# A graph and attention stack in one kernel: the pair stage gets fixed PSUM places, and the sums of its heads are scaled by ScalarE and added by GpSimd

## Chip, cores and metric

One core of a Trainium2 chip runs the whole program. Its engines are PE (matmul, with its own queue of weight loads), DVE (VectorE), ACT (ScalarE), POOL (GpSimd) and SP (SyncE, which issues DMAs). The metric is the device time of one execution in microseconds; the median of three executions of the kernel before is 1133.26 us.

## The reference, cut to what matters

The program takes 625 nodes with 512 features and 10,000 edges. A first layer adds three graph convolutions with softmax over edges and a linear attention, then a mixture of experts; a second layer adds a graph attention with eight heads of 64 and another linear attention, then a mixture of experts. The change lies in the graph attention of the second layer:

```python
score = s_src + s_dst + einsum(diff, a_dif) + einsum(abs(diff), a_abs) + einsum(hr_src * hr_dst, a_prd)
alpha_t = leaky_relu(score, 0.2).T
m = segment_max(alpha_t, src)                 # the largest of each source node
ex = exp(alpha_t - m[src])
denom = segment_sum(ex, src)[src]
att = ex / (denom + 1e-16)
out = segment_sum(att[:, :, None] * h_e[:, dst], src)   # (625, 8 * 64)
x = x + out + linear_attention(xn)
x = x + experts(layernorm(x))
```

## The kernel before, in words

Earlier stages write, for each edge and head, the part of the score with the absolute difference into DRAM tables `pairs`, one row for each pair of source and destination, and the rest of the score is a product of two arrays, `lhsx` and `rhsx`, over 66 rows. The pair stage then treats the graph as a dense matrix: for each tile i of 125 source nodes (NT = 5) and each head h (H = 8) it makes 125 x 625 scores. That is one turn, g = 8 i + h, and there are 40.

The four other engines each run a written-out loop over g; semaphores alone hold them together, and each engine keeps the order of its own loop. In turn g:

- PE (loop at L990 and after): the pair product of head g into a PSUM slot (`halves_product`, L711, four instructions); five transposes of the weighted exponentials of head g - 4 (`turn`, L694, tile `exT`); the sums of head g - 5, five products 125x96 (L1014, ten instructions), which give 64 sums and, in column 64, the denominator. They lie in PSUM slot 3, four heads in each of two banks (`head_at`).
- DVE (L1866 and after): L1874 adds the table to the product, takes the smallest negated score of each row and empties the slot; L1881 and L1883 are the leaky ReLU of the row's extreme (one column) and of the scores; L1859 (`merge`) joins the two tables for the next tile's head. For six heads back (LAG + SUM_LAG), at the fourth and eighth head of a tile, it inverts the denominators (L1894, L1896), multiplies the sums by them into `otmp` (L1898, 256 columns) and adds them to x (L1902). At the eighth it goes on to the statistics of the row (`stats_of_x`: L1332, L1334, L1336), and three turns later to the normalised row (`normed_x`, L1344).
- ScalarE: copies the transposed head g - 4 from PSUM to `exTh` (L1051, three places), then the exponential of head g (L1302).
- GpSimd: multiplies the exponential by the count of edges (L677), and once a tile raises the variance to the power -1/2 (`rsqrt_ln`, L589).
- SP: loads the tables of tile i (`pt`, `stage`) as `merged` and the pair drains of earlier tiles allow; it is not touched.

The scores of six heads lie in `S` (SCORED = 6). PSUM's four slots of two banks are dealt by a planner, `PsumRing`: jobs are listed in PE's order, job k gets slot k modulo 3 in this stage, and a job waits until the jobs that last used its banks are emptied. The jobs alternate between a pair and an `exT`, so a pair product of turn g waits for the copy of head g - 6, and the transposes of head g - 4 wait for the drain of pair g - 1. After the stage follow the transposes of the normalised rows and the second experts.

Of the kernel before, what the change touches and what calls it, by code (L numbers as in the profile page):

```python
# [29 lines left out]
ALU = mybir.AluOpType  # L30
ACT = mybir.ActivationFunctionType
# [4 lines left out]
P = 125  # L36
# [18 lines left out]
GATES = [(0, NT - 1), (NT - 1, NT)]  # L55
TURNED_LAG = 1
SUM_LAG = 2
NORM_LAG = 3
LAG = 4
NO_EDGE = -1e30  # L60
LN_EPS = 1e-5
# [23 lines left out]


BESIDE_EDGES = ("kT", "qT", "v1", "kn", "ctx", "oT", "y1", "rT")

BESIDE_SUMS = ("pair", "exT")


KEYS = (1, 3, 5, 7)
QUERIES = (9, 11, 13, 15)
# [60 lines left out]
class PsumRing:  # L154
# [5 lines left out]
    def __init__(self, ps, filled, emptied):  # L160
        self.ps, self.filled_sem, self.emptied_sem = ps, filled, emptied
        self.psum = [ps[:, 1024 * s:1024 * (s + 1)] for s in range(self.SLOTS)]
        self.place, self.nth, count = {}, [], {"act": 0, "dve": 0}
        self.banks, self.before, last = [], [], {}
        for k, (name, who) in enumerate(psum_jobs()):
            count[who] += 1
            self.place[name] = k
            self.nth.append((who, count[who]))
            at = k % (2 if name[0] in BESIDE_EDGES else 3 if name[0] in BESIDE_SUMS else
                      self.SLOTS)  # L170
            banks = (5 + name[2] % 3,) if name[:2] == ("xnT", 0) else (2 * at, 2 * at + 1)
            self.banks.append(banks)
            self.before.append({last[b] for b in banks if b in last})
            last.update((b, k) for b in banks)
# [42 lines left out]
def build_gps(nc, a, out):  # L217
    with ExitStack() as ctx:
# [344 lines left out]
        def _(pool):  # L563
# [105 lines left out]
                    gather(g + GATHERS)  # L669
                scatter(g, 1)  # L670

            for g in range(NT * H + LAG + SUM_LAG):
                i, h = divmod(g, H)
                if i < NT:
                    pool.wait_ge(sig("pair_exp"), g + 1)
                    Sg = S[:, g % SCORED, :]
                    pool.tensor_tensor(Sg, Sg, counts[:, i, 0:N].bitcast(F32),  # L677
                                       ALU.mult).then_inc(sig("pair_weighted"), 1)
                if g >= LAG + SUM_LAG and (g - LAG - SUM_LAG) % H == H - 1:
                    rsqrt_ln()  # L680


        @block.tensor
        def _(pe):
# [310 lines left out]
            for g in range(NT * H + LAG + TURNED_LAG):  # L995
# [11 lines left out]
                if 0 <= i < NT:  # L1007
                    ring.wait_emptied(pe, ("exT", i, h))
                    if i and h % 4 == 0:
                        pe.wait_ge(sig("sums_used"), 2 * i - 1 + h // 4)  # L1010
                    at = head_at(h)
                    for k in range(NT):
                        v0 = (HD + 1) * (H * k + h)
                        last = mm(sums[0:P, at:at + WIDE],  # L1014
                                  exTh[:, (i * H + h) % TURNED, P * k:P * (k + 1)],
                                  hea[:, v0:v0 + WIDE], start=(k == 0), stop=(k == NT - 1),
                                  skip_group_check=True)
                    last.then_inc(sig("head_summed"), 1)
# [29 lines left out]
        def _(act):  # L1048
# [237 lines left out]
                if e - 1 in ROWS_TURNED:  # L1286
                    rows_turned(ROWS_TURNED.index(e - 1))

            for g in range(NT * H + LAG):
                if g >= LAG:  # L1290
                    i, h = divmod(g - LAG, H)
                    slot = ring.wait_filled(act, ("exT", i, h))
                    if g - LAG >= TURNED:
                        act.wait_ge(sig("head_summed"), g - LAG - TURNED + 1)
                    ring.emptied(copy(exTh[:, (g - LAG) % TURNED, :].rearrange("p (k n) -> p k n", k=NT),
                                      slot[0:P, 0:NT * 128].rearrange("p (k n) -> p k n", k=NT)
                                      [:, :, 0:P]), ("exT", i, h))
                i, h = divmod(g, H)
                if i < NT:
                    act.wait_ge(sig("bias_ready"), g + 1)  # L1300
                    Sg = S[:, g % SCORED, :]
                    act.activation(Sg, Sg, ACT.Exp, scale=-1.0,  # L1302
                                   bias=smax[:, 1, h:h + 1]).then_inc(sig("pair_exp"), 1)


            xn_turned(3)
# [15 lines left out]
        def _(v):  # L1322
# [541 lines left out]
            for g in range(NT * H + LAG + SUM_LAG + NORM_LAG):  # L1864
# [23 lines left out]
                if 0 <= j < NT and h % 4 == 3:  # L1888
# [1 line left out]
                    v.wait_ge(sig("head_summed"), j * H + h + 1)  # L1890
                    s4 = ring.psum[3][0:P, 512 * b:512 * b + HW]\
                        .rearrange("p (h e) -> p h e", h=4)
                    o, r = otmp[:, 256 * b:256 * (b + 1)], rden[:, 4 * b:4 * (b + 1)]
                    st.did(TS(r, s4[:, :, HD], 1e-16, None, ALU.add))  # L1894
                    st.wait()
                    st.did(v.reciprocal(r, r))  # L1896
                    st.wait()
                    TT(o.rearrange("p (h e) -> p h e", h=4), s4[:, :, 0:HD],  # L1898
                       r.unsqueeze(2).to_broadcast([P, 4, HD]), ALU.mult)\
                        .then_inc(sig("sums_used"), 1)  # L1900
                    v.wait_ge(sig("sums_used"), 2 * j + b + 1)
                    st.did(TT(x[:, j, 256 * b:256 * (b + 1)], x[:, j, 256 * b:256 * (b + 1)], o,  # L1902
                              ALU.add))
                    if b:
                        st.wait()
                        stats_of_x(j)
                j, left = divmod(g - LAG - SUM_LAG - NORM_LAG, H)
                if 0 <= j < NT and left == H - 1:
                    normed_x(j)
# [101 lines left out]
```

## Time and profile before

| | us |
|---|---|
| median of 3 executions | 1133.26 (1129.52 to 1134.56) |
| profiled execution: its own time | 1134.35 |
| its span, first to last instruction | 1132.5 |
| busy in the span: PE, DVE | 998.9, 779.5 |
| busy in the span: ACT, POOL | 328.7, 326.3 |
| mean granted TensorE clock | 0.928 |

The profile is one execution. A group of instructions is named by engine, source line and what it writes and reads. Busy shares are means over stages with different limits; what holds one stage is read from its windows, the waits inside it and the chain of waits. The clock is a share of 2.4 GHz and has two levels, 1.0 and 0.5.

### The profile page before, as it was taken

Reading aid. Unit: us, or ns where it says so; the run is one execution under the profiler, and the core shown is the slowest. Engines: PE = TensorE matmul, PEld = TensorE weight load, DVE = VectorE, ACT = ScalarE, POOL = GpSimd, SP = SyncE. Lnnn points to the kernel's source line nnn. Section 1 sums busy time; section 2 is a strip of 40 time slices with the busy share of each in tenths; the row PEclk is TensorE's granted clock in tenths of the full one; section 3 lists DMA queues with packets and bytes.
Section 4 is the critical chain, followed back from the end, with each engine's and each line's share of the span. In section 5 each row is a group of like instructions: output and inputs, shape, how many; then the busy total and the mean of one; then the engine's idle time right before and its main releaser. Section 6 shows DMA issues by size and latency. Waiting matters only on the chain.

```text
span 1132.5 us, 11946 instructions
## 1 busy us (share of the span) xinstructions
PE 998.9 (88%) x4204; PEld 663.3 (59%) x4204; DVE 779.5 (69%) x1345; ACT 328.7 (29%) x573; POOL 326.3 (29%) x301
## 2 busy tenths in 40 slices
PE   7999977999999989999887969999769739888998
PEld 6974776444484446644453437776556417777874
DVE  8997776443784667744544578998878568999843
ACT  5873543132402222022123112311214203333411
POOL 1008300000200002001000127777777613433400
PEclk9999967999999989999898989999979956788999
DMA  9998200202210213001130334333333294430101
GB/s 300 306 306 256 89 14 1 93 1 110 83 38 1 78 46 108 1 0 54 46 111 1 138 85 130 104 85 99 96 97 90 85 414 181 162 111 28 70 1 46
DMA packets 65314, 115.08 MB, mean 102 GB/s; under 512 B 11393, under 2 KB 43393, under 8 KB 63341
## 3 DMA queue, kind: packets, MB, share of 16 engines
q1 hardware_dynamic: 56301, 93.08, 24.1%
q0 software_dynamic: 8960, 21.31, 6.8%
q8 instruction: 32, 0.52, 0.2%
q14 instruction: 21, 0.17, 0.0%
HBM read 85.88 MB, written 28.49 MB: 101 GB/s over the span
## 4 chain that ended last, share of the span: by engine, by line
PE 45%; DVE 25%; POOL 13%; issue 8%; DMA 7%; ACT 1%; SPq 0%; DVEq 0%; POOLq 0%; ACTq 0%
PE ps L702 17%; PE ps L838 8%; POOL arena L646 6%; DMA pairs<-arena,pairi 5%; PE ps L711 5%; POOL pairs L656 4%; DVE arena L1523 4%; PE ps L694 4%; PE ps L745 3%; DVE arena L1874 3%; DMA arena<-pairs 2%; PE ps L1014 2%; PE ps L888 2%; PE ps L774 2%; PE ps L1039 2%
## 5 line engine op out<-in xcount | busy, mean ns | idle before, releaser
L702 PE MATMUL ps<-arena 128*125 128x512 f32 x400 | 181.0, 608 | 0.0
L589 POOL TENSOR_TENSOR small<-small 125x1 f32<-125x1 f32 x50 | 33.0, 659 | 438.8 <-DVE small L1336 438.8
L702 PEld LDWEIGHTS ps<-arena 128*125 128x125 f32 x400 | 75.8, 194 | 90.2 <-issue 90.2
L702 PE MATMUL ps<-arena,xnT 128*125 128x512 f32 x280 | 123.6, 598 | 5.0 <-DVE x L1787 4.2
L694 PE MATMUL ps<-ident,arena 125*128 125x125 f32 (+3 forms) x545 | 85.6, 299 | 43.2 <-DVE small L1874 14.6
L694 PEld LDWEIGHTS ps<-ident,arena 125*128 125x128 f32 (+3 forms) x545 | 74.9, 178 | 74.8 <-issue 38.7
L921 PE MATMUL ps<-ex_low,high 125*125 125x512 f32 x400 | 107.5, 416 | 0.0
L1194 ACT ACTIVATE arena<-ps,cols 128x125 f32<-128x125 f32 x120 | 43.2, 467 | 215.5 <-PE ps L694 215.5
L656 POOL DMA_INDIRECT pairs<-arena,pairi x80 | 89.6, 1121 | 25.5 <-issue 25.2
L702 PEld LDWEIGHTS ps<-arena,xnT 128*125 128x125 f32 x280 | 52.6, 190 | 69.1 <-issue 67.7
L711 PE MATMUL ps<-arena 66*125 66x313 f32 (+3 forms) x176 | 67.2, 514 | 24.6 <-DVE small L1874 18.3
L677 POOL TENSOR_TENSOR arena<-arena,counts 125x625 f32<-125x625 f32 x40 | 57.8, 1445 | 108.2 <-ACT arena L1302 108.2
L921 PEld LDWEIGHTS ps<-ex_low,high 125*125 125x125 f32 x400 | 74.4, 194 | 16.7 <-issue 0.5
L1051 ACT ACTIVATE arena<-ps 125x625 f32<-125x625 f32 (+4 forms) x79 | 49.3, 647 | 117.9 <-PE ps L694 109.2
L838 PE MATMUL ps<-arena 128*125 128x512 f32 x160 | 70.5, 593 | 1.7 <-DVE arena L1528 1.7
L745 PE MATMUL ps<-arena 125*125 125x314 f16 x400 | 56.9, 304 | 6.8 <-DVE arena L1379 5.5
L1302 ACT ACTIVATE arena<-arena,small 125x625 f32<-125x625 f32 x40 | 32.7, 817 | 102.9 <-DVE arena L1883 102.9
L1014 PE MATMUL ps<-arena 125*125 125x96 f32 x400 | 60.0, 308 | 0.0
L745 PEld LDWEIGHTS ps<-arena 125*125 125x125 f16 x400 | 54.7, 140 | 8.9 <-DVE arena L1379 7.0
L1584 DVE TENSOR_TENSOR x<-x,ps 125x512 f32<-125x512 f32 x30 | 20.5, 686 | 56.0 <-PE ps L702 24.4
L1874 DVE CUSTOM_DVE_ANT_0 arena<-ps,arena 125x625 f32<-125x625 f32 x40 | 51.4, 1286 | 10.1 <-PE ps L711 9.9
L1014 PEld LDWEIGHTS ps<-arena 125*125 125x125 f32 x400 | 58.0, 227 | 0.0
(211 smaller groups left out, 1717.5 us busy)
## 6 DMA issues: line engine op xcount, KB each, us to landing
pairs<-fill SPq DMA_DIRECT2D x10, 2500.0 KB, 22.2
arena<-pairs SPq DMA_DIRECT2D x5, 2500.0 KB, 12.5
arena<-pairs SPq DMA_DIRECT2D x10, 1250.0 KB, 5.7
arena<-in_mw SPq DMA_DIRECT2D x6, 2048.0 KB, 8.3
arena<-in_rows SPq DMA_DIRECT2D x16, 250.0 KB
arena<-in_qkv_w SPq DMA_DIRECT2D x1, 3072.0 KB
arena<-in_cw SPq DMA_DIRECT2D x3, 1024.0 KB, 5.1
arena<-in_w_qkvT SPq DMA_DIRECT2D x1, 3072.0 KB
```

The costliest lines, as they stand in the source:

```text
L646: pool.indirect_dma_start(out=rows[:, g % GATHERS, :], out_offset=None, in_=table, in_offset=bass.IndirectOffsetOnAxis(ap=ends[:, 2 * g:2 ...
L656: pool.indirect_dma_start(out=pairs[n], out_offset=bass.IndirectOffsetOnAxis(ap=pairi[:, t:t + 1], axis=0), in_=sc[:, t % SCORES, :], in_o ...
L677: pool.tensor_tensor(Sg, Sg, counts[:, i, 0:N].bitcast(F32), ALU.mult).then_inc(sig("pair_weighted"), 1)
L694: last = pe.transpose(slot[0:n, at:at + rows], src, ident[0:rows, 0:rows])
L702: last = mm(slot[0:m, lo:hi], lhsT_of(k), rhs_of(k)[:, lo:hi], start=(k == 0), stop=(k == ks - 1))
L711: last = mm(slot[0:m, at + lo:at + hi], lhsT_of(k), rhs_of(k)[:, lo:hi], start=(k == 0), stop=(k == ks - 1))
L745: last = mm(ps[0:P, 512 * i:512 * i + HALF], one_hot[:, k, 0, P * i:P * (i + 1)], one_hot[:, k, 1, 0:HALF], start=False, stop=False, skip_ ...
L838: last = mm(slot[0:P, lo:lo + 512], nodes(hT, i)(k), w1[:, k, lo:lo + 512], start=(k == 0), stop=(k == KC - 1))
L921: last = mm(product_at[0:P, at:at + D], hotsT[e % 2][:, i, :], part[:, i, :], start=(part is hr_high and i == 0), stop=(part is hr_low and ...
L1014: last = mm(sums[0:P, at:at + WIDE], exTh[:, (i * H + h) % TURNED, P * k:P * (k + 1)], hea[:, v0:v0 + WIDE], start=(k == 0), stop=(k == NT ...
L1051: return act.activation(dst, src, ACT.Copy)
L1874: ring.emptied(v.tensor_tensor_reduce(Sg, slot[0:P, across_banks(N)], p3[:, :, h], -1.0, 3e38, ALU.add, ALU.min, smax[:, 0, h:h + 1]), ("p ...
```

## The change

The two PSUM kinds get fixed places: pairs alternate between slots 0 and 1, `exT` has slot 2. DVE keeps the inversion of the denominators; ScalarE multiplies the sums, head by head, in the same turn (its loop runs two turns longer for that); GpSimd adds them to x. GpSimd's weighting of head g waits in addition for the merge of the next turn (in the last tile, for the next head's leaky ReLU). PE makes one more product a head, into an unused part of the sums' bank, which nothing reads. The statistics come two turns later; NORM_LAG, counted from the same turn, grows from 3 to 4.

```diff
-NORM_LAG = 3
+STATS_LAG = 2
+NORM_LAG = 4
@@ PsumRing
-            at = k % (2 if name[0] in BESIDE_EDGES else 3 if name[0] in BESIDE_SUMS else
-                      self.SLOTS)
+            if name[0] == "pair":
+                at = name[2] % 2
+            elif name[0] == "exT":
+                at = 2
+            else:
+                at = k % (2 if name[0] in BESIDE_EDGES else self.SLOTS)
@@ GpSimd, in each turn
                     pool.wait_ge(sig("pair_exp"), g + 1)
+                    if (g + 1) // H + 1 < NT:
+                        pool.wait_ge(sig("merged"), H + g + 2)
+                    elif g + 1 < NT * H:
+                        pool.wait_ge(sig("bias_ready"), g + 2)
                     Sg = S[:, g % SCORED, :]
                     pool.tensor_tensor(Sg, Sg, counts[:, i, 0:N].bitcast(F32),
                                        ALU.mult).then_inc(sig("pair_weighted"), 1)
-                if g >= LAG + SUM_LAG and (g - LAG - SUM_LAG) % H == H - 1:
+                j, left = divmod(g - LAG - SUM_LAG - STATS_LAG, H)
+                if 0 <= j < NT and left == H - 1:
                     rsqrt_ln()
+                j, h = divmod(g - LAG - SUM_LAG, H)
+                if 0 <= j < NT and h % 4 == 3:
+                    b = h // 4
+                    pool.wait_ge(sig("sums_used"), 2 * j + b + 1)
+                    half = slice(256 * b, 256 * (b + 1))
+                    pool.tensor_tensor(x[:, j, half], x[:, j, half], otmp[:, half], ALU.add)\
+                        .then_inc(sig("heads_added"), 1)
@@ PE, before the sums of each head
-                    at = head_at(h)
+                    at, spare = head_at(h), 512 * (h // 4) + HW
+                    mm(sums[0:P, spare:spare + 128], ident[0:P, 0:P], hea[:, 0:128], start=True,
+                       stop=True, skip_group_check=True)
@@ ScalarE, at the end of each turn
+                j, h = divmod(g - LAG - SUM_LAG, H)
+                if 0 <= j < NT and h % 4 == 3:
+                    b = h // 4
+                    act.wait_ge(sig("sums_inverted"), 2 * j + b + 1)
+                    if j:
+                        act.wait_ge(sig("heads_added"), 2 * (j - 1) + b + 1)
+                    for n in range(4):
+                        at = 512 * b + WIDE * n
+                        last = act.activation(otmp[:, HD * (4 * b + n):HD * (4 * b + n + 1)],
+                                              ring.psum[3][0:P, at:at + HD], ACT.Copy,
+                                              scale=rden[:, 4 * b + n:4 * b + n + 1])
+                    last.then_inc(sig("sums_used"), 1)
@@ DVE
-                    o, r = otmp[:, 256 * b:256 * (b + 1)], rden[:, 4 * b:4 * (b + 1)]
+                    r = rden[:, 4 * b:4 * (b + 1)]
+                    if j:
+                        v.wait_ge(sig("sums_used"), 2 * (j - 1) + b + 1)
                     st.did(TS(r, s4[:, :, HD], 1e-16, None, ALU.add))
                     st.wait()
-                    st.did(v.reciprocal(r, r))
-                    st.wait()
-                    TT(o.rearrange("p (h e) -> p h e", h=4), s4[:, :, 0:HD],
-                       r.unsqueeze(2).to_broadcast([P, 4, HD]), ALU.mult)\
-                        .then_inc(sig("sums_used"), 1)
-                    v.wait_ge(sig("sums_used"), 2 * j + b + 1)
-                    st.did(TT(x[:, j, 256 * b:256 * (b + 1)], x[:, j, 256 * b:256 * (b + 1)], o,
-                              ALU.add))
-                    if b:
-                        st.wait()
-                        stats_of_x(j)
+                    v.reciprocal(r, r).then_inc(sig("sums_inverted"), 1)
+                j, left = divmod(g - LAG - SUM_LAG - STATS_LAG, H)
+                if 0 <= j < NT and left == H - 1:
+                    v.wait_ge(sig("heads_added"), 2 * (j + 1))
+                    stats_of_x(j)
```

## Rows read from the trace of the kernel before

**Rows 1.** The chain of waits, 900 to 1132 us, shares by line.
```profile
by line: PE ps L711 16.0%; DVE arena L1874 14.5%; DMA arena<-pairs 8.9%; PE ps L1014 8.8%; PE ps L1039 7.4%; issue 7.0%; DVE arena L1883 6.8%; PE ps L694 6.7%; DVE arena L1859 6.6%; DVE small L1881 3.7%; PE ps L1041 1.9%; DVE x L1902 1.8%; 
```

**Rows 2.** Windows: us, busy time of PE, PEld, DVE, ACT, POOL, clock, DMA, GB/s.
```profile
926.90:952.70 25.80, 21.65 (x73) 16.91 (x74) 20.85 (x36) 8.26 (x11) 9.88 (x7) 0.52 0.45 168
952.70:1040.40 87.70, 76.76 (x443) 64.71 (x441) 83.04 (x150) 32.85 (x46) 33.57 (x26) 0.84 0.34 130
1040.40:1068.20 27.80, 25.19 (x152) 21.71 (x151) 24.84 (x46) 10.93 (x16) 12.41 (x9) 0.87 0.29 100
```

**Rows 3.** Timeline, PE at full clock: start, length, line, write and read.
```profile
1055.43 1.24 PE L711 MATMUL ps<-arena 66*125 66x312 f32 x4
...
1056.51 0.71 PE L694 MATMUL ps<-ident,arena 125*125 125x125 f32 x5
...
1058.12 1.24 PE L711 MATMUL ps<-arena 66*125 66x312 f32 x4
```

**Rows 4.** Groups by line, 919.8 to 1072 us: busy us, mean ns, idle before.
```profile
L1881 DVE SCALAR_TENSOR_TENSOR small<-small 125x1 f32<-125x1 f32 x40 | 14.5, 362 | 1.4
L1902 DVE TENSOR_TENSOR x<-x,arena 125x256 f32<-125x256 f32 x8 | 7.7, 967 | 0.3
L1898 DVE TENSOR_TENSOR arena<-ps,small 125x256 f32<-125x256 f32 x8 | 3.4, 424 | 0.3
```

**Rows 5.** Timeline, DVE's turns 18 to 22 and one weighting by GpSimd.
```profile
991.57 1.27 DVE L1874 CUSTOM_DVE_ANT_0 arena<-ps,arena 125x625 f32<-125x625 f32 x1
...
992.88 0.16 DVE L1881 SCALAR_TENSOR_TENSOR small<-small 125x1 f32<-125x1 f32 x1
...
994.40 1.29 DVE L1874 CUSTOM_DVE_ANT_0 arena<-ps,arena 125x625 f32<-125x625 f32 x1
...
994.69 1.52 POOL L677 TENSOR_TENSOR arena<-arena,counts 125x625 f32<-125x625 f32 x1 [3.33 <-ACT arena L1302]
...
997.59 1.28 DVE L1874 CUSTOM_DVE_ANT_0 arena<-ps,arena 125x625 f32<-125x625 f32 x1
...
1000.77 1.28 DVE L1874 CUSTOM_DVE_ANT_0 arena<-ps,arena 125x625 f32<-125x625 f32 x1
...
1006.68 1.27 DVE L1874 CUSTOM_DVE_ANT_0 arena<-ps,arena 125x625 f32<-125x625 f32 x1
```

**Rows 6.** Timeline, PE after the end of a tile: idle before in brackets.
```profile
1008.10 0.78 PE L694 MATMUL ps<-ident,arena 125*125 125x125 f32 x5 [2.97 <-DVE small L1874]
...
1009.91 2.34 PE L711 MATMUL ps<-arena 66*125 66x312 f32 x4
...
1015.15 2.34 PE L711 MATMUL ps<-arena 66*125 66x312 f32 x4
```

**Rows 7.** Waits, 952.7 to 1040.4 us: total us, times, longest.
```profile
DVE arena L1874 <- PE ps L711: 4.3, 3, 1.6
```

**Rows 8.** Timeline, a weighting by GpSimd beside DVE in the last tile.
```profile
1055.22 1.51 POOL L677 TENSOR_TENSOR arena<-arena,counts 125x625 f32<-125x625 f32 x1 [1.92 <-ACT arena L1302]
...
1055.53 1.22 DVE L1881 SCALAR_TENSOR_TENSOR small<-small 125x1 f32<-125x1 f32 x1
```

**Rows 9.** Groups by line and form: GpSimd 600 to 700 us, ScalarE whole span.
```profile
L634 POOL TENSOR_TENSOR ex_low<-arena,ex_low 125x512 fp32r<-125x512 f32 x5 | 5.9, 1184 | 31.8 <-ACT ex_low L1229 31.8
...
L1180 ACT ACTIVATE arena<-ps,cols 128x125 f32<-128x125 f32 x20 | 7.5, 454 | 11.0 <-PE ps L694 11.0
...
L1051 ACT ACTIVATE arena<-ps 73x125 f32<-73x125 f32 x5 | 1.3, 262 | 0.0
```

**Rows 10.** GpSimd's L589, whole span: ns shortest, median, longest.
```profile
L589 POOL TENSOR_TENSOR small<-small x50: 537/548/1047, 10.8 to 1081.2; 125x1 f32<-125x1 f32 x50
```

**Rows 11.** A window of products 125x128 and neighbours (columns as in rows 2).
```profile
831.00:836.00 5.00, 5.00 (x41) 4.90 (x41) 3.61 (x6) 0.00 (x0) 3.94 (x4) 0.89 0.38 93
```

**Rows 12.** Timeline, end of the stage: the last L1874 and last L1894.
```profile
1068.23 1.30 DVE L1874 CUSTOM_DVE_ANT_0 arena<-ps,arena 125x625 f32<-125x625 f32 x1
...
1078.71 0.16 DVE L1894 TENSOR_SCALAR small<-ps 125x4 f32<-125x4 f32 x1 [4.71 <-PE ps L1014]
```

More of the change, by code:

```diff
@@ L87 @@
 BESIDE_EDGES = ("kT", "qT", "v1", "kn", "ctx", "oT", "y1", "rT")
-BESIDE_SUMS = ("pair", "exT")
 KEYS = (1, 3, 5, 7)
@@ L670, in _ @@
                 scatter(g, 1)
-            for g in range(NT * H + LAG + SUM_LAG):
+            for g in range(NT * H + LAG + SUM_LAG + STATS_LAG):
                 i, h = divmod(g, H)
@@ L1287, in _ @@
                     rows_turned(ROWS_TURNED.index(e - 1))
-            for g in range(NT * H + LAG):
-                if g >= LAG:
+            for g in range(NT * H + LAG + SUM_LAG):
+                if LAG <= g < NT * H + LAG:
                     i, h = divmod(g - LAG, H)
```

## The prediction

> **What bounds the kernel now.** I read the chain of waits first, over the last fifth of the span. PE's L711, L694 and L1014 and DVE's L1874, L1883 and L1859 share it [rows 1]: the pair stage (five node tiles of eight heads, 40 turns) has two limits that take turns. Its windows come next [rows 2]. In turns 1 to 8 (926.9 to 952.7 us) PE mostly ran at half clock; turns 8 to 31 took 87.7 us with DVE busy 95% and the clock at 0.84; turns 31 to 39 took 27.8 us.
>
> The timeline gives PE's turn at full clock: pair product, then transposes and sums until the next pair product, 1055.43 to 1058.12, so 2.69 us, 1.08 of them the pair [rows 3]. At half clock the same turn takes 5.24 (1009.91 to 1015.15) [rows 6]. DVE's turn is 2.83 us (991.57 to 994.40) or 3.19 (994.40 to 997.59) [rows 5]. The two differ in the tiny L1881: 0.16 us in the short turn [rows 5], 0.36 on average [rows 4], and 1.22 in a turn where GpSimd's L677 was running, ending with it [rows 8]. L1902 does the same: 0.97 mean [rows 4]. So a DVE turn is 2.83 + 0.20 = 3.03 on average: at full clock DVE is the bound, at half clock PE. The turn that ends a tile takes 5.91 (1000.77 to 1006.68) [rows 5]; PE meanwhile idles 3.0 us, because its transposes stand behind DVE's drain in the PSUM ring (1008.10) [rows 6], and right after that comes its long turn. For that DVE waited for PE's product three times, 4.3 us in all, the first at the very edge of the stretch [rows 7].
>
> **The change, part by part.** All differences are against the profiled execution: 1134.35 us, span 1132.5, which is 1.1 above the median of 1133.26.
>
> 1. Scaling and adding leave DVE. L1898 (0.42) and L1902 (0.97) go [rows 4], 1.39 for each half tile. Turns 8 to 31 hold six: -8.3 us. The inversion stays. They lie on DVE's path, so they count in full; next late is what follows.
>
> 2. GpSimd gets the add. Its position matters: in the GpSimd loop it stands behind the weighting of its turn, which now waits for the merge of the next turn. That weighting takes 1.5 [rows 5] and fills the one part of DVE's turn (L1874 and the read of its accumulator, 1.3 us) in which DVE was not stopped. The add therefore falls on L1881 and L1883. The trace has no 125x256 add; GpSimd needs 1.18 for 125x512 [rows 9] and 0.55 for one column [rows 10], so 0.87 halfway; I take 0.9, with 0 (it slips under idle DVE) and 1.18 as bounds. Five adds in turns 8 to 31: +4.5. The rstd power, 0.55 [rows 10], moves behind a weighting too, where before it ran under L1874: two times, +1.1.
>
> What the rows say of this meeting, the Trainium skill states as a rule (SBUF — State Buffer, section "SBUF: two separate sides"): the port pair that VectorE and GpSimd share is locked whole for an instruction. Perfetto Trace Analysis, section "Optimizing Scalar/DVE Operations", says offloading between the two "might not help". This trace agrees with the lock (L1881 held for 1.22 instead of 0.16). By these pages the adds cost their whole length, as in the sum; without a lock rival B's time would hold.
>
> 3. The later weighting. It started 0.29 us after L1874 (994.40, 994.69 [rows 5]) and would start right behind the merge, about 0.13 after. It reaches less far into L1881: 0.1 of the 0.20 saved per turn, 23 turns: -2.3. Bounds 0 and 0.20. Behind the waiting weighting stand only the rstd power and the add; who needs it, PE's transposes four turns on, has two turns in hand.
>
> 4. PSUM places. Before, transposes g-4 waited for the drain of pair g-1 and then sums and pair g+1 followed: 2.69 us to the next pair, 5.24 when cold. Now pair g+1 itself follows that drain, 1.08 (2.13 cold), and transposes and sums come behind it. PE works the same amount, but its lead over DVE grows by the transposes and sums, 1.6 warm and 3.1 cold. A half-clock stretch of some 7 to 10 us then costs DVE about 0.5 where it cost the second and third wait of [rows 7] (2.8 us): -1.8. Bounds: 0 saved, all saved. One new wait: the single exT place makes transposes g-3 wait for ScalarE's copy of g-4, which stands behind the exponential of turn g-1. By the timeline that wait ends some 2 us before a pair gets late.
>
> 5. The spare product, two instructions of 128 columns a turn. Nearest row: 41 instructions of that form and its neighbours fill 5.00 us at 0.89 clock [rows 11], 0.12 each, so 0.25 warm; bounds 0.2 and 0.5 (cold). PE's turn becomes 2.94, beside DVE's 2.83 + 0.10 = 2.93. Its cover, DVE, is just as long, so what does not align costs: I put 0.05 on 30 turns, +1.5.
>
> 6. Scaling on ScalarE: four instructions of 125x64 from PSUM. Nearest: 0.26 for a 73x125 copy, 0.45 for 128x125 with a per-partition scale [rows 9]; I take 0.33 each, 1.3 us a half. ScalarE is busy under 40% [rows 2], so it is hidden in the middle (it delays one copy, item 4's slack of 2 us holds it) and bare only at the end.
>
> 7. Row statistics two turns later: unchanged work, 5.91 - 3.05 - 1.75 = 1.1 us, split from the sums' turn, so DVE's longest turn is about 2.93 + 0.9 + 1.1 = 4.9 instead of 5.9 and PE idles 2.0 instead of 3.0 (1.75: L1898 and L1902, and 0.36 for the inversion, two instructions of L1894's 0.16 [rows 12] with their steps). Three of them lay in turns 8 to 31, now two: -1.1, given back later.
>
> **Sum.** Turns 8 to 31: -8.3 + 4.5 + 1.1 - 2.3 - 1.8 - 1.1 = -7.9. Turns 31 to 39: DVE has no merges, so without a meeting its turn is well under 2.8 and PE's 2.94 sets the pace and hides every extra: 8 x 2.94 + 1 left from the turn before = 24.5 against 27.8, -3.3. Turns 1 to 8, half clock: spare +0.4 on three turns against the larger lead and, if fuller PE work lifts the clock earlier, up to three turns at 2.9 instead of 4.5: between -3.4 and +1.3, I take -1.5. Item 5: +1.5. Tail: the drain from L1874 of turn 39 to L1894 was 10.5 us [rows 12]; five turns of transposes and sums (1.6 each), five spares and one more of sums (1.1) give 10.4, and the first waits 0.3 for ScalarE: +0.2; then scaling and adding, 1.3 + 0.9 against 0.42 for L1898 and the same for an L1902 that meets nobody, +1.4. In all -7.9 - 3.3 - 1.5 + 1.5 + 1.6 = -9.6: 1134.35 - 9.6 = 1124.8, given as 1125.
>
> **Rivals.** (B) The adds find room, since DVE gives PE's waits as gaps: another -5, and -2 of item 5: 1118. For: at half clock DVE waits 1 to 2 us a turn. Against: at full clock there is no gap of 0.9. (C) The clock falls after each tile as before (idle of 2.0 and, two turns on, 1.5) and the lead is eaten within one cold turn of 5.24 + 0.5, so each of four falls costs 2.3: 1125 + 9 = 1134. For: right after 2.97 of idle comes a turn of 5.24 [rows 6]. Against: item 4's order. (D) The other side: ScalarE becomes the link. PE's transposes wait for a copy that stands behind an exponential and four scalings; at 0.45 each they take 1.8, over the slack once DVE's own extras have used it, and PE loses 1.2 at ten halves; with the colder clock behind it 1125 + 12 + 4 = 1141. It decides when copy and scaling together end later than 2 us after their transposes. Against: ScalarE's 40%. A special case of C: the spare product lifts no clock and only costs its 0.25 to 0.5.
>
> **Numbers.** Forecast 55% (own range 1118 to 1131), B 12%, C 21%, D 12%. The range of eight in ten is 1114 to 1137: the ends of the add (0 and 1.18), of item 3 and of turns 1 to 8 are in it, D is left out. About 0.5% (5.7 us) is what can be told from no change: faster takes four fifths of the forecast and B, 56%; same the rest of it and most of C, 31%; slower D and the edge of C, 13%.
>
> **What would show it.** Right: no L1898 or L1902; turns 8 to 31 in about 80 us; turns 31 to 39 in 24.5, each near 2.9 with DVE waiting for PE; GpSimd's add just behind L677 and a long L1881 or L1883 beside it, twice a tile; L1881's mean near 0.25 elsewhere; waits of DVE for L711 under 3 us up to turn 31; PE idle of about 2 once a tile. Wrong: L1881 short beside the add (item 2); many idle stretches of PE ended by ScalarE's L1051 (D); more half clock than before and DVE waiting for pairs (C); the clock up before 948 us would favour the low end.

## The result, and the profile after

The changed kernel takes 1116.26 us (median of four, 1111.55 to 1118.98) against 1133.38 for the one before: a ratio of 0.985, interval 0.9807 to 0.9893. In a second comparison on another occasion it was 1115.52 (1114.3 to 1116.45), ratio 0.9873, interval 0.9804 to 0.9943. It is faster by about 1.4%, on the side that was forecast and inside the stated range (1114 to 1137), but 9 us below the forecast of 1125. The 17 us of the first comparison are the high end: on that second occasion the kernel before had a median of 1128.78 over 25 executions, and the difference was 13.

The profiled execution has a span of 1115.9 us, 16.6 less than before. Line numbers have moved: L1874 is now L1902, L1881 is L1909, L1883 is L1911, L1859 is L1887, L677 is L683, L711 is L725, L694 is L708, L1014 is L1030; the spare product is L1026, ScalarE's scaling L1328, GpSimd's add L693. These are the windows of turns 1 to 8, 8 to 31 and 31 to 39, with the columns of [rows 2] (busy time of PE, PEld, DVE, ACT and POOL, then the clock):

```profile
923.96:947.47 23.51, 21.56 (x84) 16.88 (x85) 20.55 (x36) 8.16 (x11) 8.62 (x6) 0.60 0.45 178
947.47:1025.70 78.23, 70.61 (x492) 59.53 (x491) 77.09 (x135) 37.80 (x71) 41.98 (x30) 1.00 0.39 148
1025.70:1049.81 24.11, 23.27 (x163) 19.88 (x163) 22.76 (x42) 12.84 (x25) 15.97 (x12) 1.00 0.32 114
```

Before, the last two stretches took 87.7 and 27.8 us at clocks of 0.84 and 0.87 [rows 2]. Now the clock is 1.00 in both: it does not fall again in the stage once it has risen in turn 6. The chain of waits over the last fifth fits that: DVE's share of the stage is up and PE's is down [rows 1].

```profile
by line: DVE arena L1902 17.3%; PE ps L725 11.6%; DVE arena L1887 11.3%; DVE arena L1911 9.6%; DMA arena<-pairs 9.5%; PE ps L1055 8.0%; PE ps L1030 6.3%; issue 5.4%; PE ps L708 5.0%; DVE small L1909 2.2%; PE ps L1057 2.0%; DVE xn L1372 1.9%
```

The windows also split the gain of turns 8 to 31. DVE was busy for 77.09 us where it was 83.04, -6.0, and idle for 1.1 where it was 4.7, -3.5.

The groups of the stage (919 to 1062 us) that are new or answer to [rows 4]:

```profile
L1909 DVE SCALAR_TENSOR_TENSOR small<-small 125x1 f32<-125x1 f32 x39 | 11.2, 288 | 1.3
L693 POOL TENSOR_TENSOR x<-x,arena 125x256 f32<-125x256 f32 x9 | 11.0, 1225 | 0.8 <-ACT arena L1328 0.8
L1328 ACT ACTIVATE arena<-ps,small 125x64 f32<-125x64 f32 x40 | 9.3, 314 | 3.4 <-DVE small L1926 3.4
L1372 DVE TENSOR_SCALAR xn<-x,small 125x512 f32<-125x512 f32 x4 | 5.5, 1380 | 1.8 <-POOL small L591 1.8
```

L1898 and L1902 of before are gone from DVE. L1909 still takes 0.29 on average, not 0.16. The new burden is L1372, which normalises a row: 1.38 us on average where 0.54 is its own length, and 1.73 in both of its places between turns 8 and 31.

By stretches, against the profiled execution of before:

| stretch | before | after | difference | forecast |
|---|---|---|---|---|
| turns 1 to 8 | 25.8 | 23.5 | -2.3 | -1.5 |
| turns 8 to 31 | 87.7 | 78.2 | -9.5 | -7.9, and +1.5 of item 5 |
| turns 31 to 39 | 27.8 | 24.1 | -3.7 | -3.3 |
| turn 39 to the experts' first product | 14.65 | 16.14 | +1.5 | +1.6 |
| all of the stage | | | -14.0 | -9.6 |
| start of the stage (first L1874 or L1902) | 919.79 | 916.91 | -2.9 | none |

The start of the stage lay between 913.9 and 919.9 us in the profiles of all kernels below, those made from before (913.9 to 919.9) and those made from after (914.4 to 917.8) alike, and no instruction ahead of it was changed. The 2.9 us are scatter of single executions.

The first row of the table is scatter too, as far as can be told: the stretch took 21.3 us in after's second profile, and 21.2 and 26.2 in the two profiles of one and the same kernel (a_no_spare, below). The kernel before has one profile of its stage, so its 25.8 has no second measure. Of the 9 us below the forecast, the stage explains 4.4, the start 2.9, and 1.5 is the profiled execution (1117.8) lying above the median.

### The profile page after: what moved, and what is told of

It is laid out like the page before. It is cut to its first block, busy times and chain, and to the rows that moved or that the text cites. A ratio compares the mean times of both kernels' runs of the same rounds, so it can differ in the third digit from the quotient of the medians.

```text
span 1115.9 us, 12191 instructions
## 1 busy us (share of the span) xinstructions
PE 990.6 (89%) x4284; PEld 655.8 (59%) x4284; DVE 770.2 (69%) x1325; ACT 337.0 (30%) x613; POOL 337.1 (30%) x311
## 4 chain that ended last, share of the span: by engine, by line
PE 44%; DVE 26%; POOL 13%; issue 8%; DMA 7%; ACT 1%; SPq 0%; POOLq 0%; DVEq 0%; ACTq 0%
PE ps L716 17%; PE ps L852 8%; POOL arena L648 6%; DMA pairs<-arena,pairi 5%; DVE arena L1551 4%; POOL pairs L658 4%; PE ps L725 4%; PE ps L708 3%; DVE arena L1902 3%; PE ps L759 3%; DVE arena L1887 2%; DVE arena L1911 2%; DMA arena<-pairs 2%; PE ps L902 2%; PE ps L788 2%
## 5 line engine op out<-in xcount | busy, mean ns | idle before, releaser
L708 PE MATMUL ps<-ident,arena 125*128 125x125 f32 (+3 forms) x545 | 79.7, 285 | 36.7 <-ACT arena L1067 8.5
L708 PEld LDWEIGHTS ps<-ident,arena 125*128 125x128 f32 (+3 forms) x545 | 69.0, 165 | 67.8 <-issue 22.8
L658 POOL DMA_INDIRECT pairs<-arena,pairi x80 | 86.5, 1082 | 25.5 <-issue 25.5
L725 PE MATMUL ps<-arena 66*125 66x313 f32 (+3 forms) x176 | 61.7, 476 | 24.7 <-DVE small L1902 17.1
L683 POOL TENSOR_TENSOR arena<-arena,counts 125x625 f32<-125x625 f32 x40 | 57.4, 1437 | 86.3 <-ACT arena L1318 73.5
L1067 ACT ACTIVATE arena<-ps 125x625 f32<-125x625 f32 (+4 forms) x79 | 49.5, 649 | 98.0 <-PE ps L708 91.1
L1839 DVE TENSOR_REDUCE arena<-arena 125x8 f32<-125x512 f32 x80 | 54.6, 683 | 2.4 <-DMA pairs<-arena,pairi 1.0
L725 PEld LDWEIGHTS ps<-arena 66*125 66x125 f32 (+1 forms) x176 | 32.9, 206 | 36.8 <-DVE small L1902 19.5
L1902 DVE CUSTOM_DVE_ANT_0 arena<-ps,arena 125x625 f32<-125x625 f32 x40 | 51.6, 1290 | 3.5 <-PE ps L725 3.4
```

The lines of the kernel that those rows point to most:

```text
L658: pool.indirect_dma_start(out=pairs[n], out_offset=bass.IndirectOffsetOnAxis(ap=pairi[:, t:t + 1], axis=0), in_=sc[:, t % SCORES, :], in_o ...
L683: pool.tensor_tensor(Sg, Sg, counts[:, i, 0:N].bitcast(F32), ALU.mult).then_inc(sig("pair_weighted"), 1)
L708: last = pe.transpose(slot[0:n, at:at + rows], src, ident[0:rows, 0:rows])
L725: last = mm(slot[0:m, at + lo:at + hi], lhsT_of(k), rhs_of(k)[:, lo:hi], start=(k == 0), stop=(k == ks - 1))
L1067: return act.activation(dst, src, ACT.Copy)
L1839: v.tensor_reduce(sc[0:P, t % SCORES, :], src.rearrange("p (h e) -> p h e", h=H), AX_X, ALU.add)\
```

## Experiments

Kernels that begin with a_ are the changed kernel with one edit, those that begin with b_ the kernel before with a part of the change. Ratios are to the kernel before on the same chip; "turns 8 to 39" is the time between those two starts of DVE's first instruction: 115.5 us before, 102.3 after and 102.4 in after's second profile. Each stretch is one profiled execution, each median 4 to 10 executions; after_again is the changed kernel once more, on the second occasion. The runs were made on three chips, where the kernel before had medians of 1129.7 (a_no_spare to a_sums_dve), 1128.8 (after_again and the first three b_) and 1130.5 us (the rest), so across those groups the ratios compare better than the medians.

| kernel | median us | ratio, interval | turns 8 to 39 |
|---|---|---|---|
| after_again | 1115.5 | 0.9873, 0.9804 to 0.9943 | 102.4 |
| a_no_spare | 1122.1 | 0.9938, 0.9902 to 0.9974 | 101.7; 108.7 in a second profile |
| a_old_places | 1117.6 | 0.990, 0.9865 to 0.9934 | 104.0 |
| a_no_late | 1116.3 | 0.988, 0.9859 to 0.9902 | 103.4 |
| a_sums_dve | 1118.4 | 0.989, 0.9866 to 0.9913 | 106.9 |
| b_spare | 1125.9 | 0.997, 0.9936 to 1.0005 | 116.5 |
| b_places | 1134.3 | 1.0032, 0.9994 to 1.007 | 125.4 |
| b_places_spare | 1125.2 | 0.9967, 0.9941 to 0.9994 | 111.7 |
| b_places_spare_late | 1120.3 | 0.9902, 0.9866 to 0.9938 | 112.0 |
| a_norm | 1111.5 | 0.9829, 0.9785 to 0.9873 | 99.7 |
| a_best | 1112.8 | 0.9848, 0.9811 to 0.9886 | 99.7 |

**a_no_spare and a_no_spare_2**: the changed kernel without the spare product (the diff is cut to it).

```diff
-                    mm(sums[0:P, spare:spare + 128], ident[0:P, 0:P], hea[:, 0:128], start=True,
-                       stop=True, skip_group_check=True)
```

> The changed kernel without the spare product of each head; nothing reads that product. In the changed kernel's trace the clock never fell between turn 7 and the end of the stage. Theory 1 (the spare product holds the clock): without it the clock falls again after tile ends, windows at 0.5 in turns 8 to 39, DVE waits for the pair product; PE's turn is 0.27 us shorter but turns 8 to 31 take 82 us or more against 78.2, and the time is about 1121 to 1125. Rival (the spare product only costs; PE's idle after a tile is shorter now, 1 to 2 us instead of 3, and that alone keeps the clock up): the clock stays at 1.00, turns 31 to 39 get faster (PE sets the pace there, 2.69 against 2.9 us a turn, about -1.5 us) and the time is 1113 to 1116.

> a_no_spare once more, for another profile: its ten executions spread from 1111 to 1130 us and its one profile had no fall of the clock. Theory 1 (without the spare product the clock falls in some executions and then stays low for many turns): a profile with a stretch at 0.5 in turns 8 to 39 and DVE waiting for pairs, 5.2 us a turn, or, if this execution is a fast one again, none. Rival (the spread comes from elsewhere in the program): a slow execution whose turns 8 to 39 take 101.7 us as in the first profile.

The ten executions spread from 1111.24 to 1130.09 us, after_again's four over 2.2 us and the first comparison's four over 7.4. The mean granted clock of each execution goes with its time: 0.946 to 0.948 in the three fastest (up to 1115.2 us), 0.937 and 0.936 in the next two, 0.927 to 0.931 in the five slowest (from 1124.7 us). All eight executions of the changed kernel lie between 0.944 and 0.949. The first profile was a lucky one, of the fastest of the ten: clock 1.00, turns 8 to 31 in 78.2, as the rival has it. The second, 1124.59 us, shows what the first hides. Windows of turns 1 to 8, 8 to 31 and 31 to 39 of a_no_spare_2:

```profile
922.33:948.52 26.19, 24.24 (x76) 18.67 (x77) 20.53 (x36) 8.26 (x11) 10.11 (x7) 0.50 0.46 172
948.52:1028.26 79.74, 70.69 (x447) 59.17 (x446) 76.62 (x136) 37.94 (x70) 39.83 (x29) 0.94 0.37 141
1028.26:1057.26 29.00, 27.89 (x147) 24.00 (x147) 22.15 (x43) 12.96 (x25) 15.11 (x12) 0.76 0.27 95
```

and PE's timeline where the clock fell for the second time:

```profile
1034.35 1.32 PE L725 MATMUL ps<-arena 66*125 66x312 f32 x4
1036.78 1.05 PE L708 MATMUL ps<-ident,arena 125*125 125x125 f32 x5 [1.11 <-ACT arena L1065]
1037.63 2.26 PE L1028 MATMUL ps<-arena 125*125 125x96 f32 x10
1039.68 2.34 PE L725 MATMUL ps<-arena 66*125 66x312 f32 x4
1041.82 1.25 PE L708 MATMUL ps<-ident,arena 125*125 125x125 f32 x5
1042.87 2.26 PE L1028 MATMUL ps<-arena 125*125 125x96 f32 x10
1044.92 2.34 PE L725 MATMUL ps<-arena 66*125 66x312 f32 x4
```

There a turn takes 5.24 us (1039.68 to 1044.92), and DVE waited 9.9 us for L725 between 947 and 1052. The first theory holds: without the spare product the clock is lower in seven executions of ten. Keeping it up is worth some 6.5 us in the median (0.9938 against 0.9873, intervals apart only for the first comparison's 0.985); the three kernels below that have the product and were run on a_no_spare's chip, each short of another part, lie at 1116.3 to 1118.4. With the product PE's turn is 2.91 us at full clock, without it 2.70, so the time that it costs is visible too: 0.65 us in turns 31 to 39 (24.11 against 23.46) and 1.0 in the end of the stage (16.14 against 15.11), small beside it.

Why the clock falls in one execution and not in the next stays open. The same piece of idle, 1.11 us ahead of the same transposes, stands in the first profile at 1029.38 us, and the clock stayed at 1.00 there. So neither the order of the work nor the length of that piece decides alone.

**a_old_places**: the changed kernel with the three rotating slots (the definition of BESIDE_SUMS, as before, is left out).

```diff
-            if name[0] == "pair":
-                at = name[2] % 2
-            elif name[0] == "exT":
-                at = 2
-            else:
-                at = k % (2 if name[0] in BESIDE_EDGES else self.SLOTS)
+            at = k % (2 if name[0] in BESIDE_EDGES else 3 if name[0] in BESIDE_SUMS else
+                      self.SLOTS)
```

> The changed kernel with the three rotating PSUM slots of before for the pair products and the turned exponentials. Theory 1 (the places give PE a longer lead, which matters only where the clock is low, and it was low only in turns 1 to 7): PE again waits for L1902's drain before the transposes; turns 1 to 8 take 24.5 to 26 us against 23.5, turns 8 to 31 within 1 us of 78.2 if the clock holds: time 1117 to 1120. Rival (the places are what keeps PE's idle short, and so the clock): PE idles 2 us or more before the transposes at tile ends, the clock falls at least twice after turn 8, turns 8 to 31 take 82 us or more, time 1122 to 1127.

Turns 8 to 31 took 79.3 us at clock 0.96, turns 31 to 39 24.7 at 1.00: one fall (of 7 us, after an idle of PE of 1.6) where the rival wanted two, and where the first theory had none. The waits (total, times, longest) from 947 to 1052 us, of a_old_places and then of after_again:

```profile
PE ps L707 <- DVE small L1901: 7.8, 7, 1.8
DVE arena L1901 <- PE ps L724: 3.3, 6, 1.1
```

```profile
PE ps L708 <- ACT arena L1067: 8.4, 12, 1.1
DVE arena L1902 <- PE ps L725: 0.7, 1, 0.7
```

With the places PE idles as much in sum, but in 12 pieces of at most 1.1 us instead of 7 of up to 1.8, and the releaser that the profile names is ScalarE's copy and no longer DVE's drain. The places are worth 1.6 us in turns 8 to 39 and cost 0.6 in the end of the stage (15.52 against 16.14); in time, 0.990 against 0.985 and 0.9873 does not settle it.

**a_no_late**: without the added wait of the weighting.

```diff
-                    if (g + 1) // H + 1 < NT:
-                        pool.wait_ge(sig("merged"), H + g + 2)
-                    elif g + 1 < NT * H:
-                        pool.wait_ge(sig("bias_ready"), g + 2)
```

> The changed kernel without the added wait of GpSimd's weighting for the next turn's merge (or leaky ReLU). Theory 1 (the wait keeps the weighting off L1909): mean of L1909 rises from 0.29 to 0.36 us or more, and to 1.2 in the last tile, where a DVE turn becomes 3.2 us again: turns 8 to 31 take 79.5 to 80.5 against 78.2, turns 31 to 39 take 26 against 24.1, time 1119. Rival (the wait is worth nothing, since PE's 2.96 us sets the turn anyway, and it delays the last weighting): same times within 1 us.

L1909's counterpart rose to 0.48 us on average from 0.30 (947 to 1065 us), as theory 1 has it:

```profile
L1905 DVE SCALAR_TENSOR_TENSOR small<-small 125x1 f32<-125x1 f32 x31 | 14.9, 480 | 1.1
```

but turns 8 to 31 took 78.7 and turns 31 to 39 24.7, +0.4 and +0.6, and the end of the stage 16.8, +0.6. In turns 8 to 31 L1909's counterpart cost 1.9 us more and the merge 1.7 less (0.85 on average against 0.92): what the wait saves on the one it pays on the other. The clock was down for 3 us at 1020. The wait is worth one to two microseconds in the stage, near the rival, and nothing that the time shows (1116.3 us).

**a_sums_dve**: scaling and adding back on DVE, all else kept (DVE's part of the edit; the parts of ScalarE and GpSimd are taken out).

```diff
-                    v.reciprocal(r, r).then_inc(sig("sums_inverted"), 1)
+                    st.did(v.reciprocal(r, r))
+                    st.wait()
+                    o = otmp[:, 256 * b:256 * (b + 1)]
+                    TT(o.rearrange("p (h e) -> p h e", h=4), s4[:, :, 0:HD],
+                       r.unsqueeze(2).to_broadcast([P, 4, HD]), ALU.mult)\
+                        .then_inc(sig("sums_used"), 1)
+                    v.wait_ge(sig("sums_used"), 2 * j + b + 1)
+                    TT(x[:, j, 256 * b:256 * (b + 1)], x[:, j, 256 * b:256 * (b + 1)], o,
+                       ALU.add).then_inc(sig("heads_added"), 1)
```

> The changed kernel with the scaling and the addition of the sums back on DVE, all else kept. Theory 1 (what leaves DVE is what is gained): each half tile costs DVE 0.42 for the scaling and 0.42 to 1.2 for the addition (which meets GpSimd's weighting, now earlier in DVE's turn), against about 0.55 for GpSimd's add: turns 8 to 31 take 82 to 84 us against 78.2, and a tile-end idle of PE of 2 us or more lets the clock fall once or twice; the end of the stage is 1.3 us shorter; time 1120 to 1123. Rival (the sums were hidden or the GpSimd add costs the same): turns 8 to 31 within 1.5 us of 78.2, time within 2 us of 1116.

Turns 8 to 31 took 82.5 us, clock 0.96; turns 31 to 39 24.4; the end of the stage was 0.8 us shorter (15.35 against 16.14). Theory 1 by its stretch and its one fall of the clock: the moved sums are worth 4.3 us in turns 8 to 31 and cost 0.8 at the end, where 1.3 was expected. The fall is not what cost: DVE was busy for 80.9 us against 77.1 and waited 0.3 for L725's counterpart. The median, 1118.4 against 1115.5, lies between the two theories.

**b_spare, b_places, b_places_spare**: the parts for PE alone, in the kernel before (the edits are those of the change). Each profiled execution was among the three slowest of its ten.

> The kernel before with nothing but the spare product of each head on PE (its result is read by nobody). Theory 1 (the spare product keeps the clock): without any other change, the falls after tile ends become rarer or the half-clock stretches shorter; turns 8 to 31, 87.7 us before, take 84 to 86, and the time is 4 to 6 us under before. Rival (DVE's long turn at the tile end leaves PE idle for 3 us, the clock falls whatever PE does in the other turns, and each cold turn is 0.4 us longer): clock in turns 8 to 31 again about 0.84, 88 to 89.5 us, time 0 to +3 against before.

> The kernel before with nothing but the fixed PSUM places (pairs in slots 0 and 1, exT in slot 2). Theory 1 (the longer lead of PE hides cold stretches from DVE): the clock falls as before, but DVE's waits for the pair product in turns 8 to 39 shrink from 6.7 us to 2 or less, and the time is 3 to 6 us under before. Rival (a cold PE is short of throughput and not of lead, 5.24 us a turn against DVE's 3.0): waits of 5 us or more stay, time within 2 us of before.

> The kernel before with the fixed PSUM places and the spare product, the sums still on DVE and the statistics still in the same turn. Theory 1 (both together hold the clock only where PE's idle at a tile end is short, and here DVE's long turn of 5.9 to 6.4 us stays): the clock still falls at least twice in turns 8 to 39; time 3 to 7 us under before. Rival (the two alone do it, and the moved sums and statistics add only their own DVE time): clock 1.00 in turns 8 to 39, turns 8 to 31 in 83 to 85 us, time 9 to 12 us under before.

b_spare: turns 8 to 31 in 88.9 us, clock 0.90, ratio 0.997 with 1 inside the interval. In windows of 1 us the clock was down for 10, 7 and 7 us after turn 8, where before it was 3, 10, 10 and 10: DVE's long turns of 5.9 to 6.4 us are still there, and in the stage nothing is gained, as the rival has it. The median, 2.9 us under before, lies between the two.

b_places is the surprise: both theories wanted the same or less, and turns 8 to 39 take 9.9 us more. Its windows of turns 31 to 39, then of four pieces inside, and DVE's waits there:

```profile
1035.50:1070.24 34.74, 33.80 (x136) 29.35 (x137) 22.37 (x47) 11.63 (x17) 12.40 (x9) 0.56 0.23 80
```

```profile
1046.00:1050.00 4.00, 4.00 (x18) 3.62 (x17) 2.18 (x4) 1.06 (x2) 0.73 (x1) 0.50 0.35 128
1050.00:1054.00 4.00, 4.00 (x15) 3.25 (x15) 1.35 (x3) 0.90 (x2) 1.50 (x1) 0.50 0.07 28
1054.00:1058.00 4.00, 4.00 (x15) 3.25 (x15) 0.99 (x3) 1.06 (x2) 1.50 (x1) 0.50 0.03 10
1058.00:1062.00 4.00, 4.00 (x17) 3.63 (x17) 2.03 (x4) 1.51 (x2) 1.00 (x1) 0.50 0.00 0
```

```profile
1047.38 1.29 DVE L1878 CUSTOM_DVE_ANT_0 arena<-ps,arena 125x625 f32<-125x625 f32 x1 [1.80 <-PE ps L715]
1052.62 1.30 DVE L1878 CUSTOM_DVE_ANT_0 arena<-ps,arena 125x625 f32<-125x625 f32 x1 [3.02 <-PE ps L715]
1057.85 1.29 DVE L1878 CUSTOM_DVE_ANT_0 arena<-ps,arena 125x625 f32<-125x625 f32 x1 [3.01 <-PE ps L715]
```

PE was busy without a gap and its clock stayed at 0.50 (1.2 GHz); in windows of 1 us it was down for 7 us from 958, for 24 from 1002 and for 30 from 1036, more than five turns. The first of these stretches cost DVE no wait at all, the second 5.9 us. In the third the waits were 0.5, then 1.8, then 3.0 in each of three turns: the lead of one pair is used up after two turns. So the rival of b_places was right on the mechanism and too mild on the size. In time its ratio, 1.0032, is not told from 1. Why the stretches were so long here, with PE busy throughout, stays open.

b_places_spare: the same with the spare product. The long cold stretches are gone (10 and 3 us; clock 0.92 and 1.00), the one of 10 us cost DVE a single wait of 0.6, DVE's longest turns of 6.36 us remain, turns 8 to 39 take 111.7 us, -3.8 against before. In the time: 0.9967, a median 3.6 us under before. That is theory 1's lower edge.

**b_places_spare_late**: the three parts that are not sums or statistics.

> The kernel before with the places, the spare product and the later weighting; sums on DVE, statistics in the sums' turn. It stands between b_places_spare (turns 8 to 39 in 111.7 us) and a_sums_dve (106.9 us). Theory 1 (of these 4.8 us the larger part is the statistics' delay, because the long turn of 5.9 to 6.4 us lets the clock fall and the delay splits it): 110 to 112 us for turns 8 to 39, clock under 1.00. Rival (the later weighting does it, since it keeps GpSimd off L1881 and L1902): 107 to 108.5 us, L1902's kind of add near 0.42 and the longest turn near 5.3.

112.0 us for turns 8 to 39, clocks 0.98 and 0.82: theory 1, by this profile. What brings it to a_sums_dve's 106.9 is the delay of the statistics (with NORM_LAG): DVE's end-of-tile turn falls from 6.24 to 5.05 us, and in turns 31 to 39 the clock stays up (24.4 against 28.1 us).

The other executions speak in part for the rival. The profiled one was the slowest of eight, with a mean clock of 0.939; five of the eight have 0.942 to 0.946, as the changed kernel has, where none of b_places_spare's ten is above 0.940. By the ratios the later weighting brought 0.9967 to 0.9902, intervals just apart, and the delay of the statistics 0.9902 to 0.989, intervals one over the other. So in time most of this step seems to be the later weighting's; how much of it is the clock, no profile of a fast execution shows.

**a_norm**: the normalised row one turn later and ahead of the merge.

```diff
-NORM_LAG = 4
+NORM_LAG = 5
+                    j, left = divmod(g - LAG - SUM_LAG - NORM_LAG, H)
+                    if 0 <= j < NT and left == H - 1:
+                        normed_x(j)
                     if i + 1 < NT:
                         merge(i + 1, h)
@@ at the end of the turn
-                if 0 <= j < NT and left == H - 1:
+                if i >= NT and 0 <= j < NT and left == H - 1:
                     normed_x(j)
```

> The changed kernel with the normalised row one turn later and ahead of the merge instead of behind it. In the changed kernel's trace the normalising L1372 takes up to 1.73 us in the stage instead of 0.54, because the weighting that the merge has just released runs ahead of it. Theory 1 (what DVE does behind the merge on two SBUF ports pays the whole weighting): L1372 0.54 to 0.6 everywhere, about 1.1 us saved at each of tiles 0 to 2 in turns 8 to 31 (two to three of them, -2 to -3.3 us: 75 to 76 against 78.2), time 1112 to 1114. Rival (PE's turn of 2.9 sets the pace behind it and takes the gain back): turns 8 to 31 within 0.7 us of 78.2.

The trace of after_again shows what is undone. The weighting, just released by the merge, starts 0.06 us ahead of L1372, which then lasts 1.73:

```profile
978.87 1.50 POOL L683 TENSOR_TENSOR arena<-arena,counts 125x625 f32<-125x625 f32 x1 [0.44 <-ACT arena L1318]
978.93 1.73 DVE L1372 TENSOR_SCALAR xn<-x,small 125x512 f32<-125x512 f32 x1
```

and that of a_norm, where it stands ahead of the merge:

```profile
977.71 0.54 DVE L1372 TENSOR_SCALAR xn<-x,small 125x512 f32<-125x512 f32 x1
978.16 0.80 DVE L1887 TENSOR_TENSOR arena<-arena 125x625 f32<-125x625 f32 x1
```

Turns 8 to 31: 76.0 us, -2.3; turns 31 to 39 23.75. Theory 1, L1372 at 0.54 in all five of its places, and the lowest median of all, 1111.5. Its interval (0.9785 to 0.9873) overlaps the changed kernel's, so the gain is shown by the stage and not by the time.

**a_best**: a_norm, and DVE does the sums of the last tile itself (DVE's part of the edit; ScalarE and GpSimd leave that tile out).

```diff
+                    if j == NT - 1:
+                        v.wait_ge(sig("sums_inverted"), 2 * j + b + 1)
+                        if not b:
+                            v.wait_ge(sig("heads_added"), 2 * j)
+                        for n in range(4):
+                            xs = x[:, j, HD * (4 * b + n):HD * (4 * b + n + 1)]
+                            st.did(STT(out=xs, in0=s4[:, n, 0:HD], scalar=r[:, n:n + 1], in1=xs,
+                                       op0=ALU.mult, op1=ALU.add))
+                        st.wait()
+                        v.sem_inc(sig("sums_used"), 1)
+                        v.sem_inc(sig("heads_added"), 1)
```

> a_norm, and in the last tile alone DVE scales and adds the sums itself, one instruction per head that reads PSUM and x, so that the end of the stage does not pass through ScalarE and GpSimd. Theory 1 (the end of the stage is bare: there scaling takes 1.3 and adding 0.73 us with two steps between engines, against four instructions of about 0.2): turn 39 to the first product of the experts 15.0 to 15.4 us against 16.15; with a_norm's gain 1110 to 1113. Rival (the end waits for something else, PE's drain or the transposes): 16 us again and the time of a_norm.

The end of the stage takes 15.47 us against 16.13 in a_norm: 0.7 saved where 0.7 to 1.1 were expected. The four instructions take 0.86 us (ScalarE's four 0.93, GpSimd's add 0.73 after it). The median, 1112.8, is not below a_norm's.

## Why the prediction was right, and where it was wrong

The sign and the range held, and three of four stretches came within 1 us of their forecasts. The first of those three is luck: turns 1 to 8 vary by 5 us between executions of one kernel. The fourth, turns 8 to 31, was forecast at -6.4 with item 5 and came to -9.5. What was forecast of DVE's own work there adds up to -6.1 (items 1, 2, 3 and 7), and its busy time fell by 6.0. What was forecast of its waits adds up to -0.3 (items 4 and 5), and its idle time fell by 3.5, of which 2.8 were waits for PE in cold stretches. So the work was priced well in sum, and the waits were not. Item by item:

- **Item 1 and 2, the sums leave DVE**: -8.3 + 4.5 = -3.8 in turns 8 to 31; a_sums_dve against after gives -4.3, 3.8 of it busy time. The add was priced at 0.9 on L1881 and L1883. It costs DVE 0.5 to 0.6, and on the merge: it is issued as L1911 starts, 0.03 us behind it, and L1887 then lasts 1.33 instead of 0.80. From the trace of after, 957 to 960 us:

```profile
958.08 0.20 DVE L1909 SCALAR_TENSOR_TENSOR small<-small 125x1 f32<-125x1 f32 x1
958.23 1.36 POOL L693 TENSOR_TENSOR x<-x,arena 125x256 f32<-125x256 f32 x1
958.92 1.33 DVE L1887 TENSOR_TENSOR arena<-arena 125x625 f32<-125x625 f32 x1
```

  The add is 0.73 long where nothing is beside it and 1.36 here, and L1911 keeps its own 0.80, so the add ran behind L1911 and ahead of L1887. This agrees with the lock that the Trainium skill states in SBUF — State Buffer, section "SBUF: two separate sides": who comes first has the ports for a whole instruction. What the add did not cost, the normalised row did: L1372 twice at 1.73, 1.2 over its own length each time, where the item had 0.55 for the rstd power and nothing for the row. Rival B's gap was not needed.
- **Item 3, the later weighting**: -2.3 taken, 0 to -4.6 bounded; a_no_late gives -0.4 in turns 8 to 31 and -0.6 in turns 31 to 39. The part on L1881 was near (-1.9); the +1.7 on the merge had no term of its own.
- **Item 4, the places**: "A half-clock stretch of some 7 to 10 us then costs DVE about 0.5" was right for stretches of that length: none for 7 us in b_places, 0.6 for 10 us in b_places_spare, against 1.1 to 1.6 each in the profile of before. The step that failed is that the stretches were taken as given, with the length that they had before. In b_places they lasted 24 and 30 us, where throughput is short and not lead, and cost waits of 3.0 us turn after turn. In the whole change there was none behind turn 7, so the waits of 2.8 us did go, but through the clock.
- **Item 5, the spare product**: its price was right (PE's turn 2.91, forecast 2.94) and its role was missed. It was counted as +1.5 of cost behind turn 8; the prediction grants it a lift of the clock only in turns 1 to 8, and only as possible. a_no_spare shows it is worth 6.5 us in the median: it takes falls out of a kernel that otherwise has a lower clock in most executions. Items 4 and 5 gave -0.3 against the 3.5 us of idle that went: about 3 of the missing 4.4 us of the stage.
- **Item 6, ScalarE**: four scalings take 0.93 us, forecast 1.3; hidden in the middle as said. The prediction's sign of rival D did come, 12 idle stretches of PE ended by ScalarE's copy (L1067, L1051 of before), 8.3 us in all. Rival D did not: each is 1.1 us at most, and DVE waited for PE once, for 0.7. The sign was badly chosen, for PE has slack there. The end of the stage, +1.6 forecast and +1.5 measured.
- **Item 7, statistics**: -1.1 in turns 8 to 31 for the work that shifts. That the long turn is split gave 5.1 us in turns 8 to 39 between the profiles of b_places_spare_late and a_sums_dve, through the clock, but only 0.001 between their ratios (0.9902 and 0.989): the worth of the split in time is not shown. The expected idle of 2.0 us once a tile was not there; the longest was 1.1.
- **Turns 31 to 39**: 24.5 forecast, 24.1 measured, the last ones at 2.8 to 2.9 us.

Rival C's premise (idle of 2.0 lets the clock fall each time) fell with the rest: the idle came in pieces of up to 1.1 us. The parts do not add up in the profiles: in turns 8 to 39, spare and places alone gain nothing (+1.0 and +9.9 us), together they give -3.8, and with the shorter DVE turns -13.2.

## What to carry to other kernels

When two engines share a bound and one has two clock levels, price an edit by what it does to the clock's falls, and run it several times: one profile of a_no_spare would have said that the spare product only costs. Look at the mean clock of every execution before you trust the stretches of the one that was profiled. A longer lead covers a short slow stretch (0.6 us lost in 10 us) and not a long one (11 us lost in 30), where the engine is short of throughput. And when a wait is moved so that GpSimd starts right behind one DVE instruction, look at what DVE does next: it can pay most of GpSimd's instruction (L1372, 1.2 us of a weighting of 1.50).

## What the runs showed of the hardware

- TensorE, busy without a gap, stayed at 0.50 of its clock (1.2 GHz) through the windows of b_places shown above, in a stretch of 30 us. The longest half-clock stretch after turn 8 was 14 us in the other kernels without the spare product (a_no_spare_2) and 10 us in the ten profiles with it (b_spare, b_places_spare, b_places_spare_late).
- With the clock at 1.00, 12 pieces of idle up to 1.1 us did not bring it down in either of after's profiles, nor 18 pieces up to 1.3 us in a_no_spare's first. In a_no_spare_2 a piece of 1.11 us stands where it fell, and in a_sums_dve, which has the spare product, one of 1.12.
- GpSimd's 125x256 addition takes 0.73 us alone, and 1.36 when issued 0.03 us behind a DVE instruction of 0.80; DVE's 125x512 normalisation 0.54 alone and 1.73 behind a weighting.
- Four ScalarE instructions 125x64 from PSUM with a scale per partition: 0.31 us each, and 0.93 for four in a row, since their records overlap.
